# Another order for setup and turn 0 of a fused attention and experts kernel, with the masks of eight heads on GpSimd

## The chip, the cores and the metric

The kernel runs on one core of one Trainium2 chip. The metric is device time in microseconds (us): the median of several executions. A core has TensorE (PE), VectorE (DVE), ScalarE (ACT) and GpSimd (POOL), each with its own queue of instructions, and SyncE (SP), whose queue here issues every transfer. The engines meet only at semaphores.

## What is computed

For 8 batches of 256 tokens of width 128 (`x` is 8 x 256 x 128; the last layer of the reference would pick 8 // 16 = 0 tokens for each of its heads, so that only its layer norm is left):

```python
xn  = ln(x, g_norm);  q = xn @ Wq;  k, v = split(xn @ Wkv)      # 16 heads of 64, one k and v for all
k, v = concat([null_k, k]), concat([null_v, v])
sim = 8 * l2norm(q)*q_scale @ (l2norm(k)*k_scale).T + attn_bias  # attn_bias = small network of the distance
sim = where(causal, -max, sim);  sim = where(mask, sim, -max)
x1  = moe0(ln(softmax(sim) @ v @ Wout, g_out))                   # 8 experts, top 2, and a shared one
x2  = x + x1
out = x2 + (ln(moe1(x2, cond)) * ln_g + ln_b)                     # 8 small experts, top 2, and a shared one
```

What matters for this change: before the first head of batch 0 can be scored, a small network with two layer norms must give the bias by distance. It goes to DRAM and comes back as a table of 16 heads (`bias_all`). Per batch and head, the mask of tokens is added to this table (`bias_b`).

## The kernel before

The program is written out by hand for each engine: setup, then ten turns (b = 0 to 9) of sixteen heads each. Turn b holds the attention of batch b, the preparation of batch b+1 (normalised tokens, queries, keys, their norms), the first experts of batch b-1 and the second layer of batch b-2. Turns 0 and 1 also split the expert weights into a high and a low part, ten pieces, ScalarE the high (`split_hi`) and VectorE the low part (`split_lo`, L1101). At turn 1, head 6, TensorE waits for the last of them (L645).

Each engine runs strictly in the order of its own program. Scores of two heads are made 3 heads ahead (`scores`, L447); VectorE adds the masked bias and takes the minimum (`score_min`, L1114); ScalarE takes the exponential (`exps`, L838); TensorE transposes (`p_transposes`) and multiplies with the values. `scores` of the next pair waits until the reductions of the last one are done (L450).

In setup, the second layer of the bias network (`bias_layer(1, ...)`, L1543) has three places in which other work is put: after the variance, after the gain, and after the hidden step. GpSimd takes inverse roots by `pow` (`inverse_root`), squares q for the norms (`square`, L991) and normalises q (`normalise_q`, L1005). VectorE sums the squares (`sum_squares`, L1194) and makes the inverse norms in nine chained steps (`inverse_norms`, `normalise_k`). The squares have two buffers, so square k waits for sum k-2.

The bias of a head is masked by two additions (`mask_bias`, L284): 257 and 129 columns, since the upper half of the queries needs all keys and the lower half only 128. For batch 0 VectorE does all sixteen heads (`first_masks(p)`, L1175, two heads each; four pairs in setup, four in turn 0 at heads 0, 2, 4 and 6). For batch b+1 GpSimd does head h in turn b once its old bias is read (`batch_mask`, L984), which waits for the mask row of `take_mask(b)`, at head 1 of each turn.

`bank_m` is one PSUM bank with many users in a fixed order (`M_ALL`, L67); in setup some of them have banks of their own (`set_bank`, L341). Queries 0 (`QP0`) come before the keys (`KT`) there, and both use `bank_m`. The statistics of the tokens of batches 2 to 7 (`x_stats(2 * T, B * T)`, L1450) are taken at once at turn 0, head 7.

Of the kernel before, what the change touches and what calls it, by code (L numbers as in the profile page):

```python
# [10 lines left out]
ALU = mybir.AluOpType  # L11
# [98 lines left out]
def m_order(has):  # L110
    return [name for name, part in M_ALL if has[part]]
# [53 lines left out]
def build(nc, x_in, mask_in, split_in, down_in, rows_in, krows_in, cols_in, mats_in, sel_dram, rel_dram, out):  # L165
    with ExitStack() as ctx:
# [150 lines left out]
        batch_bias, mask_ready, first_bias = sem("batch_bias"), sem("mask_ready"), sem("first_bias")  # L317
# [17 lines left out]
        NET0_VAR, X0_VAR, NET1_VAR, X1_VAR, X_VAR = range(1, 6)  # L335
        NET0_ROOT, X0_ROOT, NET1_ROOT, X1_ROOT, X_ROOT = range(2, 7)
        NK_T, NV_T, COND_T0, COND_T1, COND, NULL_OUT = range(1, 7)
        KT_ZEROED, NK_COLUMNS, NV_COPIED, LOGIT, SET = range(1, 6)
        COND_COPIED0, COND_COPIED1 = range(1, 3)

        set_bank = {"Q0": bank_m, "Q1": bank_g, "Q2": bank_u, "Q3": bank_d, "KV": bank_s[0]}  # L341
# [85 lines left out]
        def _(pe):  # L427
# [99 lines left out]
            def k_transposes(b, has):  # L527
                take_m("KT", b, has)
                pe.wait_ge(kn_ready, b + 2)
                for t in range(T):  # L530
                    mm = nc.tensor.transpose(bank_m[:, t * P:(t + 1) * P], kn[:, t, :], ident)
                mm.then_inc(m_full, 1)
# [207 lines left out]
            q_round(3, -1, first)  # L740
            hidden_transposes(1)
            kv_round(-1, first)
# [7 lines left out]
            for half, dst in enumerate((bank_u, bank_g)):  # L750
# [8 lines left out]
            scores(0, 0, m_use("KT", -1, first))  # L759
# [12 lines left out]
        def _(act):  # L772
# [58 lines left out]
            def copy_k(b, has):  # L831
# [3 lines left out]
                nc.scalar.activation(kT[:, SB0:SB0 + P], bank_m[:, 0:P], ACT.Copy,  # L835
# [120 lines left out]
            copy_q_round(1, -1, first)  # L956
            net_tanh(1)
            copy_q_round(2, -1, first)
# [7 lines left out]
            act.wait_ge(set_dve, KT_ZEROED)  # L966
            copy_q(0, 0, -1, first)
            copy_k(-1, first)
# [10 lines left out]
        def _(pool):  # L979
# [42 lines left out]
            def turn(b, has):  # L1022
                for h in range(HEADS):
# [55 lines left out]
        def _(dve):  # L1079
# [34 lines left out]
            def score_min(h, b):  # L1114
# [3 lines left out]
                if b == 0:  # L1118
                    dve.wait_ge(first_bias, h + 1)
                else:  # L1120
                    dve.wait_ge(batch_bias, n - HEADS + 1)
# [243 lines left out]
            def turn(b, has):  # L1365
                att, pre, moe, tail = (has[n] for n in ("att", "pre", "moe", "tail"))
                m, m1 = b - 1, b - 2
                for h in range(HEADS):
# [52 lines left out]
                    if pre:  # L1421
                        if h == 1:
# [23 lines left out]
                    if isinstance(b, int) and b == 0:  # L1446
                        if h in (0, 2, 4, 6):
                            first_masks(HALF // 2 + h // 2)
                        if h == 7:
                            x_stats(2 * T, B * T)  # L1450
                        if h == 10:
                            dve.wait_ge(set_root, X_ROOT)
# [3 lines left out]
                            V.tensor_copy(null_out[:], bank_u[:, 0:D]).then_inc(set_dve, 1)  # L1456

# [69 lines left out]
            def mask_and_key():  # L1527
                null_key()
# [5 lines left out]
            for i in range(2):  # L1534
# [18 lines left out]
            dve.wait_ge(ld_krows, 16)  # L1553
            null = krow("null_bias")
# [79 lines left out]
```

## Time and profile before

| | before |
|---|---|
| median of 3 runs | 596.52 us (594.45 to 598.6) |
| the profiled execution | 597.15 us, span 595.3 us, 12611 instructions |
| PE / DVE / ACT / POOL busy | 519.7 / 425.8 / 319.9 / 258.1 us |
| mean granted clock of TensorE | 0.951 |
| chain that ended last | PE 57%, DVE 23%, issue 10%, ACT 8% |
| TensorE busy, tenths of 40 slices | 2479688899989998999899999999899879988876 |
| granted clock, tenths | 9859868999999999999999998999999999999997 |

The span runs from the first to the last instruction; about 2 us of the execution lie outside of it. A slice is 14.9 us: the first three are setup and the start of turn 0, the sixth is the start of turn 1. Busy is the time in which an instruction of the engine is on record, also where it only waits for a port.

### The profile page before, as it was taken

The page shows a single profiled execution, that of the slowest core. Times are in us where ns is not written, and L with a number is a line of the kernel's source. Part 1 is how long each engine was busy: PE and PEld are TensorE (multiplying, and loading weights), DVE is VectorE, ACT ScalarE, POOL GpSimd, SP SyncE. Part 2 cuts the span into 40 slices and gives each one's busy share as a digit, 9 for nine tenths or more (in the row PEclk, how much of TensorE's full clock was granted, in tenths as well). Part 3 has the DMA queues.
Part 4 walks back from the last instruction along what each step waited for, and adds up shares of the span by engine and source line. Part 5 has one row for each costly group of instructions (what it writes and reads, how often), then busy time and mean ns, then how long its engine had stood idle before and what let it go on. Part 6 is the DMA issues. An engine that isn't in the chain of part 4 may idle for free.

```text
span 595.3 us, 12611 instructions
## 1 busy us (share of the span) xinstructions
PE 519.7 (87%) x4036; PEld 431.4 (72%) x4036; DVE 425.8 (72%) x1746; ACT 319.9 (54%) x1011; POOL 258.1 (43%) x348
## 2 busy tenths in 40 slices
PE   2479688899989998999899999999899879988876
PEld 1246456688877977887778777887788667877865
DVE  4978935696578866796768766985689654764864
ACT  2347675556556575566565655566555644541211
POOL 3619658443651747182835475264718200202000
PEclk9859868999999999999999998999999989999997
DMA  7261230101101021102110210102110211010000
GB/s 200 71 250 43 78 96 23 37 2 27 48 2 36 2 47 37 38 2 46 37 37 1 47 37 3 36 3 46 37 37 1 46 37 35 2 43 4 1 10 9
DMA packets 29921, 23.71 MB, mean 40 GB/s; under 512 B 1752, under 2 KB 27928, under 8 KB 29728
## 3 DMA queue, kind: packets, MB, share of 16 engines
q1 hardware_dynamic: 29856, 22.91, 14.8%
q8 instruction: 33, 0.54, 0.4%
q14 instruction: 32, 0.26, 0.2%
HBM read 21.65 MB, written 1.25 MB: 38 GB/s over the span
## 4 chain that ended last, share of the span: by engine, by line
PE 57%; DVE 23%; issue 10%; ACT 8%; DMA 1%; POOL 0%; DVEq 0%; SPq 0%; ACTq 0%; POOLq 0%
PE bank_s L455 8%; PE bank_d L575 8%; PE bank_m L496 5%; PE bank_pv L479 4%; PE bank_g L430 4%; DVE prob L1126 3%; DVE hid L1296 3%; PE bank_d L604 2%; PE bank_g L432 2%; PE bank_g L431 2%; ACT act_g L863 2%; PE bank_pt L465 2%; ACT prob L844 2%; DVE acc L1319 2%; PE bank_u L430 2%
## 5 line engine op out<-in xcount | busy, mean ns | idle before, releaser
L844 ACT ACTIVATE prob<-prob,s_min 128x129 f32<-128x129 f32 (+1 forms) x256 | 114.3, 451 | 44.5 <-DVE s_min L1126 44.3
L287 POOL TENSOR_TENSOR bias_b<-bias_all,mask_row 128x257 f32<-128x257 f32 x112 | 79.3, 708 | 25.0 <-DVE mask_row L1171 25.0
L1126 DVE CUSTOM_DVE_ANT_0 prob<-bank_s,bias_b 128x129 f32<-128x129 f32 (+1 forms) x256 | 80.7, 353 | 10.8 <-issue 9.4
L853 ACT ACTIVATE probT<-bank_pt 128x384 f32<-128x384 f32 x128 | 62.2, 486 | 38.0 <-PE bank_pt L467 37.6
L575 PE MATMUL bank_d<-down,hid 128*128 128x128 f32 x576 | 77.2, 277 | 2.1 <-DVE acc L1319 1.8
L455 PE MATMUL bank_s<-kT,qT 64*128 64x129 f32 (+1 forms) x512 | 64.8, 374 | 11.8 <-DVE s_min L1126 10.8
L1020 POOL TENSOR_TENSOR oT<-oT,r_rep 128x1024 f32<-128x1024 f32 x16 | 38.2, 2388 | 83.0 <-DMA r_rep<-bias_by_distance 83.0
L575 PEld LDWEIGHTS bank_d<-down,hid 128*128 128x128 f32 x576 | 69.9, 191 | 4.2 <-DVE acc L1319 4.0
L1013 POOL TENSOR_TENSOR qn<-q_raw,rn 128x512 f32<-128x512 f32 x32 | 34.7, 1089 | 87.6 <-DVE rn L1099 87.5
L863 ACT ACTIVATE act_g<-bank_g 128x512 f32<-128x512 f32 x72 | 42.4, 589 | 56.4 <-PE bank_g L432 56.4
L1296 DVE SCALAR_TENSOR_TENSOR hid<-act_g,bank_g 128x512 f32<-128x512 f32 x72 | 49.1, 681 | 32.6 <-ACT act_g L863 31.8
L430 PE MATMUL bank_g<-yT_hi,w_hi 128*128 128x256 f32 x184 | 61.2, 333 | 7.5 <-DVE hid L1296 4.1
L1305 DVE TENSOR_TENSOR hid<-hid,bank_u 128x512 f32<-128x512 f32 x96 | 63.8, 665 | 3.3
L455 PEld LDWEIGHTS bank_s<-kT,qT 64*128 64x128 f32 x512 | 37.2, 203 | 24.3 <-issue 21.5
L430 PE MATMUL bank_u<-yT_hi,w_hi 128*128 128x256 f32 x184 | 52.7, 286 | 0.0
L431 PE MATMUL bank_u<-yT_hi,w_lo 128*128 128x256 f32 x184 | 52.3, 284 | 0.0
L431 PE MATMUL bank_g<-yT_hi,w_lo 128*128 128x256 f32 x184 | 52.2, 284 | 0.0
L432 PE MATMUL bank_g<-yT_lo,w_hi 128*128 128x256 f32 x184 | 52.2, 284 | 0.0
L432 PE MATMUL bank_u<-yT_lo,w_hi 128*128 128x256 f32 x184 | 52.2, 284 | 0.0
L288 POOL TENSOR_TENSOR bias_b<-bias_all,mask_row 128x129 f32<-128x129 f32 x112 | 51.3, 458 | 0.0
L479 PE MATMUL bank_pv<-probT,val 128*64 128x256 f32 x128 | 42.5, 415 | 9.3 <-ACT oT L806 9.3
L430 PEld LDWEIGHTS bank_g<-yT_hi,w_hi 128*128 128x128 f32 x184 | 35.1, 191 | 20.5 <-DVE hid L1296 9.8
(225 smaller groups left out, 1366.2 us busy)
## 6 DMA issues: line engine op xcount, KB each, us to landing
r_rep<-bias_by_distance SPq DMA_DIRECT2D x44, 256.0 KB, 4.0
hid<-in_split SPq DMA_DIRECT2D x9, 295.0 KB, 2.9
bias_all<-bias_by_distance SPq DMA_DIRECT2D x8, 256.0 KB, 4.9
down<-in_down SPq DMA_DIRECT2D x1, 1984.0 KB, 10.6
out<-norm SPq DMA_DIRECT2D x8, 128.0 KB, 3.9
x_sb<-in_x SPq DMA_DIRECT2D x1, 768.0 KB, 8.9
bias_b<-in_split SPq DMA_DIRECT2D x1, 584.0 KB, 6.2
oT<-in_rows SPq DMA_DIRECT2D x1, 384.0 KB, 6.8
```

The lines of the kernel that those rows point to most:

```text
L287: engine.tensor_tensor(bias_b[:, h, SB1:SB1 + S + 1], bias_all[:, h, :], mask[:, SB1:SB1 + S + 1], ALU.add)
L430: nc.tensor.matmul(dst, a_hi, b_hi, start=True, stop=False)
L431: nc.tensor.matmul(dst, a_lo, b_hi, start=False, stop=False)
L432: return nc.tensor.matmul(dst, a_hi, b_lo, start=False, stop=True)
L455: mm = nc.tensor.matmul(bank_s[j][:, at:at + w], q[rows, t * P:(t + 1) * P], kT[rows, at:at + w], start=True, stop=True)
L479: nc.tensor.matmul(low, val[:, 0, :], first[:, 0:S], start=True, stop=False)
L575: mm = nc.tensor.matmul(bank_d[:, t * D:(t + 1) * D], hid[:, h0:h0 + P], dn("w2", e * HC + c), start=(c == 0), stop=(c == HC - 1))
L844: i = nc.scalar.activation(p[:, at:at + w], p[:, at:at + w], ACT.Exp, scale=-1.0, bias=s_min[:, n % PROBS, t:t + 1], accum_out=s_sum[:, t, ...
L853: nc.scalar.activation(probT[:, h % 4, :], bank_pt[:, 0:3 * P], ACT.Copy).then_inc(pt_copied, 1)
L1126: i = V.tensor_tensor_reduce(out=prob[:, n % PROBS, at:at + w], in0=bank_s[h % 2][:, at:at + w], in1=bias_b[:, h, at:at + w], scale=1.0, s ...
L1296: i = V.scalar_tensor_tensor(out=h, in0=act_g[:, 0:w], scalar=1.0, in1=bank_g[:, 0:w], op0=ALU.add, op1=ALU.mult)
L1305: V.tensor_tensor(h, h, bank_u[:, 0:w], ALU.mult).then_inc(u_read, 1)
```

## The change

Eight edits, all in setup, turn 0 and turn 1:

1. GpSimd's squares wait until the second layer's gain is applied (`net_dve`, `TANH1_IN`), and the inverse root of tokens 256 to 511 comes behind the squares, not among them.
2. VectorE: the mask row of batch 0 moves from within the second layer to behind the keys. The null column of the bias table takes the place of the statistics of tokens 256 to 511, and these go behind the bias by distance.
3. TensorE does the key and value round ahead of the hidden transposes, ScalarE the copy of query round 2 ahead of the tanh.
4. The keys are transposed first, into `bank_pt`, and the queries after them; ScalarE copies in that order.
5. GpSimd waits for `kn_ready` before it normalises q.
6. GpSimd masks heads 8 to 15 of batch 0 right behind the normalised queries of batch 0, under a new semaphore `late_bias`.
7. VectorE masks heads 0 to 7 in another order (a pair, two reductions, a pair, the mask row of batch 1, two reductions, the values' shift, the tokens of batch 1, two pairs), and none in turn 0.
8. The statistics at turn 0, head 7 are those of batch 2 alone (2 columns, not 12). The other ten columns move to turn 1: VectorE at head 4, GpSimd's root at head 9, VectorE's wait at head 15.

No instruction of arithmetic is added or removed but one more call of `pow` and of each small chain that comes of cutting the statistics in two.

```diff
 def m_order(has):
-    return [name for name, part in M_ALL if has[part]]
+    names = [name for name, part in M_ALL if has[part]]
+    if not has["att"] and has["pre"]:
+        names.remove("KT")
+        names.insert(names.index("QP0"), "KT")
+    return names
...
-        set_bank = {"Q0": bank_m, "Q1": bank_g, "Q2": bank_u, "Q3": bank_d, "KV": bank_s[0]}
+        set_bank = {"Q0": bank_m, "Q1": bank_g, "Q2": bank_u, "Q3": bank_d, "KV": bank_s[0],
+                    "KT": bank_pt}
...
-            hidden_transposes(1)
             kv_round(-1, first)
+            hidden_transposes(1)
...
+            k_transposes(-1, first)
             q_transposes(0, 0, -1, first)
-            k_transposes(-1, first)
...
-                    if isinstance(b, int) and b == 0 and h == 9:
+                    if b == 0 and h == 9:
+                        pool.wait_ge(set_var, X2_VAR)
+                        inverse_root(x_rstd[:, 2 * T:3 * T], x_var[:, 2 * T:3 * T]).then_inc(set_root, 1)
+                    if b == 1 and h == 9:
                         pool.wait_ge(set_var, X_VAR)
-                        inverse_root(x_rstd[:, 2 * T:B * T], x_var[:, 2 * T:B * T]).then_inc(set_root, 1)
+                        inverse_root(x_rstd[:, 3 * T:B * T], x_var[:, 3 * T:B * T]).then_inc(set_root, 1)
...
+            pool.wait_ge(net_dve, TANH1_IN)
             for k in range(QROUNDS):
                 square(k, -1, first)
-                if k == 1:
-                    pool.wait_ge(set_var, X1_VAR)
-                    inverse_root(x_rstd[:, T:2 * T], x_var[:, T:2 * T]).then_inc(set_root, 1)
+            pool.wait_ge(set_var, X1_VAR)
+            inverse_root(x_rstd[:, T:2 * T], x_var[:, T:2 * T]).then_inc(set_root, 1)
+            pool.wait_ge(kn_ready, 1)
             for g in range(GROUPS):
                 normalise_q(g, -1, first)
+            pool.wait_ge(mask_ready, 1)
+            pool.wait_ge(set_dve, NULL_COLUMN)
+            for h in range(HALF, HEADS):
+                if h % 2 == 0:
+                    pool.wait_ge(bias_loaded[h // 2], 16)
+                mask_bias(nc.gpsimd, h, 0).then_inc(late_bias, 1)
...
-                        if h == 1:
+                        if h == 1 and b > 0:
                             take_mask(b)
...
-                        if h in (0, 2, 4, 6):
-                            first_masks(HALF // 2 + h // 2)
                         if h == 7:
-                            x_stats(2 * T, B * T)
+                            dve.wait_ge(ld_x, 16)
+                            x_stats(2 * T, 3 * T)
...
+                    if b == 1 and h == 4:
+                        x_stats(3 * T, B * T)
+                    if b == 1 and h == HEADS - 1:
+                        dve.wait_ge(set_root, X_ROOT)
...
-            bias_layer(1, mask_and_key, second_stats, lambda: sum_squares(0, -1))
+            bias_layer(1, null_key, null_column, lambda: sum_squares(0, -1))
             sum_squares(1, -1)
-            sum_squares(2, -1)
             dve.wait_ge(net_pe, HW2)
             V.tensor_scalar(rel[:, 0:S], bank_pv[0:HEADS, 0:S], col("b2", HEADS), -1.0, ALU.add,
                             ALU.mult).then_inc(rel_ready, 1)
+            second_stats()
+            sum_squares(2, -1)
...
+            mask_of_first()
...
+            first_masks(0)
+            score_min(0, 0)
+            score_min(1, 0)
+            first_masks(1)
+            take_mask(0)
+            score_min(2, 0)
+            score_min(3, 0)
+            shift_values(0)
             dve.wait_ge(set_root, X1_ROOT)
             normalise_x(0)
-
-            dve.wait_ge(head_lo, 2)
-            first_masks(0)
-            first_masks(1)
-            score_min(0, 0)
-            score_min(1, 0)
             first_masks(2)
-            score_min(2, 0)
-            score_min(3, 0)
             first_masks(3)
```

The line numbers of the new kernel are not those of the old one. On VectorE, in the second layer of the bias network during setup, the old program reads so (`mask_row` is the mask of batch 0, `act_g` the layer's rows, `x_stat` the statistics, `ss` the sums of squares, and `prob` holds the bias by distance, which ends this part):

```order
L1171 SCALAR_TENSOR_TENSOR mask_row<-mask_u,big 128x256 [waits set_big,ld_mask,steps_set]
L1171 SCALAR_TENSOR_TENSOR mask_row<-mask_u,big 128x128
L1481 SCALAR_TENSOR_TENSOR act_g<-act_g,y_mv,y_rstd 128x128 [waits set_root]
L1481 SCALAR_TENSOR_TENSOR act_g<-act_g,y_mv,y_rstd 128x128
L1486 SCALAR_TENSOR_TENSOR act_g<-act_g,oT 128x256 [waits steps_set]
L1499 BN_STATS x_stat<-x_sb 128x6 [waits ld_x1]
...
L1491 SCALAR_TENSOR_TENSOR act_g<-act_g 128x256 [waits net_act]
L1202 TENSOR_REDUCE ss<-sq 128x8 [waits sq_ready]
L1494 COPY acc<-bank_pt 128x256 [waits net_pe]
L1202 TENSOR_REDUCE ss<-sq 128x8 [waits sq_ready] x2
L1547 TENSOR_SCALAR prob<-bank_pv,cols 16x256 [waits net_pe]
```

The new one, at the same place:

```order
L1505 SCALAR_TENSOR_TENSOR act_g<-act_g,y_mv,y_rstd 128x128 [waits set_root,steps_set]
L1505 SCALAR_TENSOR_TENSOR act_g<-act_g,y_mv,y_rstd 128x128
L1510 SCALAR_TENSOR_TENSOR act_g<-act_g,oT 128x256 [waits steps_set]
L1554 SCALAR_TENSOR_TENSOR bias_all<-krows 128x16 [waits ld_krows]
L1515 SCALAR_TENSOR_TENSOR act_g<-act_g 128x256 [waits net_act]
L1223 TENSOR_REDUCE ss<-sq 128x8 [waits sq_ready]
L1518 COPY acc<-bank_pt 128x256 [waits net_pe]
L1223 TENSOR_REDUCE ss<-sq 128x8 [waits sq_ready]
L1575 TENSOR_SCALAR prob<-bank_pv,cols 16x256 [waits net_pe]
L1523 BN_STATS x_stat<-x_sb 128x6 [waits ld_x1]
```

The mask row, the statistics and one sum have left the part ahead of the bias by distance.

On GpSimd, from the normalised queries (`qn`) of batch 0 on, the old program goes to the masks of batch 1, the first of which waits for a reduction (`s_read`):

```order
L1013 TENSOR_TENSOR qn<-q_raw,rn 128x2x256 [waits steps_pre]
L1013 TENSOR_TENSOR qn<-q_raw,rn 128x2x256 x3
L287 TENSOR_TENSOR bias_b<-bias_all,mask_row 128x257 [waits mask_ready,s_read]
L288 TENSOR_TENSOR bias_b<-bias_all,mask_row 128x129
L287 TENSOR_TENSOR bias_b<-bias_all,mask_row 128x257 [waits s_read]
```

The new one has the sixteen additions for heads 8 to 15 of batch 0 between the two (the first and the last are shown):

```order
L1022 TENSOR_TENSOR qn<-q_raw,rn 128x2x256 [waits steps_pre,kn_ready]
L1022 TENSOR_TENSOR qn<-q_raw,rn 128x2x256 x3
L291 TENSOR_TENSOR bias_b<-bias_all,mask_row 128x257 [waits bias_loaded4,set_dve,mask_ready]
L292 TENSOR_TENSOR bias_b<-bias_all,mask_row 128x129
...
L292 TENSOR_TENSOR bias_b<-bias_all,mask_row 128x129
L291 TENSOR_TENSOR bias_b<-bias_all,mask_row 128x257 [waits mask_ready,s_read]
```

So GpSimd's masks start where it stood idle before, and the masks of batch 1 come behind them.

On VectorE, at the end of head 4 of turn 1 (`y_var` belongs to the layer norm behind the attention, `r_sum` to the sums of the softmax), the new program has the ten statistics, where the old one goes from the sum to the reciprocal:

```order
L1176 TENSOR_SCALAR y_var<-y_mv 128x2 [waits steps_norm]
L1223 TENSOR_REDUCE ss<-sq 128x8 [waits sq_ready]
L1523 BN_STATS x_stat<-x_sb 128x6 x10
L1526 BN_AGGR x_mv<-x_stat 128x2 [waits steps_set]
L1526 BN_AGGR x_mv<-x_stat 128x2 x9
L1528 TENSOR_SCALAR x_var<-x_mv 128x10 [waits steps_set]
L1155 RECIPROCAL r_sum<-s_sum 128x2x4x2 [waits p_ready]
```

At head 7 of turn 0 there are two of each instead of twelve.

## Rows read from the trace of the kernel before

**Rows 1.** PE's waits from 32 to 87 us: in total, times, longest

```profile
PE bank_s L455 <- DVE s_min L1126: 4.9, 2, 3.2
```

**Rows 2.** Timeline of VectorE, setup: start, duration, engine, line, operation, [idle before]

```profile
8.97 0.61 DVE L1481 SCALAR_TENSOR_TENSOR act_g<-act_g,y_mv,y_rstd 128x128 f32<-128x128 f32 x2
...
15.57 1.47 DVE L1171 SCALAR_TENSOR_TENSOR mask_row<-mask_u,big 128x256 f32<-128x256 uint8 x2
16.97 1.39 DVE L1481 SCALAR_TENSOR_TENSOR act_g<-act_g,y_mv,y_rstd 128x128 f32<-128x128 f32 x2
...
22.44 0.46 DVE L1547 TENSOR_SCALAR prob<-bank_pv,cols 16x256 f32<-16x256 f32 x1
...
25.78 1.34 DVE L1218 TENSOR_TENSOR kn<-kv_raw,rn 128x128 f32<-128x128 f32 x2
```

**Rows 3.** Timeline of GpSimd, setup

```profile
15.75 2.19 POOL L1003 TENSOR_TENSOR sq<-q_raw 128x512 f32<-128x512 f32 x2
...
25.83 4.25 POOL L1013 TENSOR_TENSOR qn<-q_raw,rn 128x512 f32<-128x512 f32 x4 [2.67 <-DVE rn L1099]
```

**Rows 4.** Windows: length, busy PE, PEld, DVE, ACT, POOL, then PEclk, DMA, GB/s

```profile
70.30:83.40 13.10, 12.04 (x57) 7.68 (x59) 6.81 (x28) 9.19 (x32) 12.56 (x16) 0.50 0.26 69
...
90.40:93.50 3.10, 2.99 (x9) 1.94 (x8) 3.10 (x10) 1.73 (x6) 2.48 (x3) 0.50 0.01 3
```

**Rows 5.** Timeline of TensorE: scores in setup and turn 0

```profile
29.92 1.66 PE L455 MATMUL bank_s<-kT,qT 64*128 64x129 f32 x8 [0.92 <-ACT kT L835]
...
63.88 0.93 PE L455 MATMUL bank_s<-kT,qT 64*128 64x129 f32 x8
...
70.59 1.66 PE L455 MATMUL bank_s<-kT,qT 64*128 64x129 f32 x8 [3.20 <-DVE s_min L1126]
```

**Rows 6.** Timeline of VectorE, then of GpSimd: masks and tokens, turn 0

```profile
30.41 0.42 DVE L287 TENSOR_TENSOR bias_b<-bias_all,mask_row 128x257 f32<-128x257 f32 x1
...
41.40 0.48 DVE L1191 SCALAR_TENSOR_TENSOR xnT_lo<-bank_m,cols,xnT_hi 128x256 fp32r<-128x256 f32 x1 [2.44 <-ACT xnT_hi L793]
...
43.47 0.68 DVE L287 TENSOR_TENSOR bias_b<-bias_all,mask_row 128x257 f32<-128x257 f32 x1
...
45.37 0.50 DVE L288 TENSOR_TENSOR bias_b<-bias_all,mask_row 128x129 f32<-128x129 f32 x1
...
43.13 0.73 POOL L287 TENSOR_TENSOR bias_b<-bias_all,mask_row 128x257 f32<-128x257 f32 x1 [13.05 <-DVE mask_row L1171]
...
45.69 0.69 POOL L287 TENSOR_TENSOR bias_b<-bias_all,mask_row 128x257 f32<-128x257 f32 x1
```

**Rows 7.** Timeline of VectorE: score reductions of heads 0, 2, 12 and 13

```profile
32.58 0.28 DVE L1126 CUSTOM_DVE_ANT_0 prob<-bank_s,bias_b 128x129 f32<-128x129 f32 x1
...
35.60 0.28 DVE L1126 CUSTOM_DVE_ANT_0 prob<-bank_s,bias_b 128x129 f32<-128x129 f32 x1 [0.73 <-issue]
...
66.39 0.29 DVE L1126 CUSTOM_DVE_ANT_0 prob<-bank_s,bias_b 128x129 f32<-128x129 f32 x1
...
69.80 0.28 DVE L1126 CUSTOM_DVE_ANT_0 prob<-bank_s,bias_b 128x129 f32<-128x129 f32 x1
```

**Rows 8.** Timeline of VectorE, then of GpSimd: statistics of turn 0

```profile
61.47 2.40 DVE L1499 BATCH_NORM_STATS2 x_stat<-x_sb 128x6 f32<-128x128 f32 x12
63.91 0.91 DVE L1502 BATCH_NORM_AGGREGATE x_mv<-x_stat 128x2 f32<-128x6 f32 x12
...
65.10 2.28 POOL L982 TENSOR_TENSOR x_rstd<-x_var,minus_half 128x12 f32<-128x12 f32 x1 [5.01 <-DVE x_var L1504]
```

**Rows 9.** Timeline of VectorE, TensorE and GpSimd: turn 1, heads 5 to 9

```profile
104.25 0.26 DVE L1134 RECIPROCAL r_sum<-s_sum 128x16 f32<-128x16 f32 x1 [0.43 <-ACT prob L844]
...
107.38 0.75 DVE L1105 TENSOR_TENSOR w_lo<-hid,w_hi 128x578 fp32r<-128x578 f32 x1
...
108.19 0.33 PE L465 MATMUL bank_pt<-mats,prob 128*128 128x128 f32 x1 [1.32 <-DVE w_lo L1105]
...
126.91 1.15 POOL L1013 TENSOR_TENSOR qn<-q_raw,rn 128x512 f32<-128x512 f32 x1 [14.19 <-DVE rn L1099]
```

More of the change, by code:

```diff
@@ L316, in build @@
         kn_ready, val_ready = sem("kn_ready"), sem("val_ready")
-        batch_bias, mask_ready, first_bias = sem("batch_bias"), sem("mask_ready"), sem("first_bias")
+        batch_bias, mask_ready = sem("batch_bias"), sem("mask_ready")
+        first_bias, late_bias = sem("first_bias"), sem("late_bias")
         s_full, s_read, p_ready = sem("s_full"), sem("s_read"), sem("p_ready")
@@ L333, in build @@
         TANH0_IN, HS0, HT0_COPIED, TANH1_IN, HS1, HT1_COPIED = range(1, 7)
-        NET0_VAR, X0_VAR, NET1_VAR, X1_VAR, X_VAR = range(1, 6)
-        NET0_ROOT, X0_ROOT, NET1_ROOT, X1_ROOT, X_ROOT = range(2, 7)
+        NET0_VAR, X0_VAR, NET1_VAR, X1_VAR, X2_VAR, X_VAR = range(1, 7)
+        NET0_ROOT, X0_ROOT, NET1_ROOT, X1_ROOT, X2_ROOT, X_ROOT = range(2, 8)
         NK_T, NV_T, COND_T0, COND_T1, COND, NULL_OUT = range(1, 7)
-        KT_ZEROED, NK_COLUMNS, NV_COPIED, LOGIT, SET = range(1, 6)
+        KT_ZEROED, NULL_COLUMN, NK_COLUMNS, NV_COPIED, LOGIT, SET = range(1, 7)
         COND_COPIED0, COND_COPIED1 = range(1, 3)
-        set_bank = {"Q0": bank_m, "Q1": bank_g, "Q2": bank_u, "Q3": bank_d, "KV": bank_s[0]}
+        set_bank = {"Q0": bank_m, "Q1": bank_g, "Q2": bank_u, "Q3": bank_d, "KV": bank_s[0],
+                    "KT": bank_pt}
         @block.sync
@@ L527, in k_transposes @@
             def k_transposes(b, has):
-                take_m("KT", b, has)
+                dst = set_bank["KT"] if b == -1 else bank_m
+                if b != -1:
+                    take_m("KT", b, has)
                 pe.wait_ge(kn_ready, b + 2)
                 for t in range(T):
-                    mm = nc.tensor.transpose(bank_m[:, t * P:(t + 1) * P], kn[:, t, :], ident)
+                    mm = nc.tensor.transpose(dst[:, t * P:(t + 1) * P], kn[:, t, :], ident)
                 mm.then_inc(m_full, 1)
@@ L740, in _ @@
             q_round(3, -1, first)
+            kv_round(-1, first)
             hidden_transposes(1)
-            kv_round(-1, first)
             pe.wait_ge(net_dve, HT1_COPIED)
@@ L755, in _ @@
                 mm.then_inc(set_pe, 1)
+            k_transposes(-1, first)
             q_transposes(0, 0, -1, first)
-            k_transposes(-1, first)
             pe.wait_ge(set_dve, NK_COLUMNS)
-            scores(0, 0, m_use("KT", -1, first))
+            scores(0, 0, m_use("QP0", -1, first))
             q_transposes(1, 0, -1, first)
@@ L956, in _ @@
             copy_q_round(1, -1, first)
+            copy_q_round(2, -1, first)
             net_tanh(1)
-            copy_q_round(2, -1, first)
             copy_q_round(3, -1, first)
@@ L966, in _ @@
             act.wait_ge(set_dve, KT_ZEROED)
+            copy_k(-1, first)
             copy_q(0, 0, -1, first)
-            copy_k(-1, first)
             copy_q(1, 0, -1, first)
@@ L1117, in score_min @@
                 dve.wait_ge(s_full, n + 1)
-                if b == 0:
+                if b == 0 and h < HALF:
                     dve.wait_ge(first_bias, h + 1)
+                elif b == 0:
+                    dve.wait_ge(late_bias, h - HALF + 1)
                 else:
@@ L1525, in null_key, with null_column, mask_of_first @@
                 chain.link(V.tensor_reduce(ss[:, NSUM - 1:NSUM], nk_sq[:, 0:DH], AX, ALU.add))
-            def mask_and_key():
-                null_key()
+            def null_column():
+                dve.wait_ge(ld_krows, 16)
+                null = krow("null_bias")
+                V.scalar_tensor_tensor(out=bias_all[:, :, S], in0=null, scalar=-2.0, in1=null, op0=ALU.mult,
+                                       op1=ALU.add).then_inc(set_dve, 1)
+            def mask_of_first():
                 dve.wait_ge(ld_mask, 16)
@@ L1552, in _ @@
             normalise_k(-1)
-            dve.wait_ge(ld_krows, 16)
-            null = krow("null_bias")
-            V.scalar_tensor_tensor(out=bias_all[:, :, S], in0=null, scalar=-2.0, in1=null, op0=ALU.mult, op1=ALU.add)
             chain.link(V.tensor_tensor(nk_scale, kscale[:], rn[:, NSUM - 1:NSUM], ALU.mult))
```

10 lines of the change are left out of this document (5 added, 5 removed).

## Prediction

> **What bounds the kernel now.** I read the waits of TensorE first: between 32 and 87 us two waits for VectorE's reductions make 4.9 us, the longest 3.2 [rows 1]. From turn 1's second half to the last turn it is busy nearly all the time, so a change in setup, turn 0 or early turn 1 moves the end by as much as it moves the point where that stretch begins. The change touches nothing later, so I followed the timeline from setup to turn 1, head 6. The reader is to see four things in the rows. First, VectorE instructions with two inputs in SBUF stretch when GpSimd runs: the two-piece subtraction at L1481 takes 0.61 us at 8.97 us and 1.39 us at 16.97 us, where GpSimd squares [rows 2, 3]. Second, the scores of turn 0 cost 1.66 us at half clock and 0.93 us at full clock [rows 4, 5]. Third, TensorE waits 3.20 us for VectorE before the scores at 70.59 us, and its clock is low from 70.3 to 83.4 us [rows 4, 5]. Fourth, in turn 1 it waits for the split of the last weight piece.
>
> **Setup.** The mask of batch 0 leaves the place between the second variance and its normalisation: 1.40 us from its start at 15.57 to the next at 16.97. With the squares held back the subtraction takes 0.61 instead of 1.39: 0.78 us. The statistics of tokens 256 to 511 go behind the bias table: 0.9 us. That is 3.1 us less before the table at 22.44 [rows 2]. Against it stand the tanh behind the third query copy (0.2) and a lock wait of the hidden step, which now meets the first square (0.45; bounds 0 and one square, 1.1) [rows 3]. The table is ready 2.4 us earlier, near 20.5, and its eight loads land as much earlier; no first mask waits for them.
>
> The squares start at 16.9 instead of 15.75, but run on without the root between them. The last three sums follow the statistics, so the norms end about 0.9 us earlier: the keys start at 24.9 instead of 25.78. GpSimd waits for them, so they run alone: about 0.5 us, not 1.34. The first normalised queries start at 25.4 instead of 25.83 [rows 2, 3]. Key transposes (0.7), two copies (0.8) and the query's own transposes and copy (26.5 to 27.65) end together near 27.7. The first scores start there instead of at 29.92: 2.2 us earlier [rows 5].
>
> **Masks of heads 0 to 7, now beside GpSimd.** This is the term that decides most. Alone, two heads on VectorE take 1.08 us: the eight instructions of four heads fill 30.41 to the reduction at 32.58, 0.27 us each [rows 6, 7]. With GpSimd on masks too they take 2.40 us, from 43.47 to the end of the fourth at 45.87; GpSimd then needs 1.28 us a head, its first mask at 43.13 and that of its third head at 45.69 [rows 6]. So an instruction of VectorE with two inputs in SBUF costs about 0.62 us beside GpSimd's masks, and about one GpSimd instruction, 1.06 us, beside its query normalisation (four in 4.25) [rows 3]. Before, heads 0 to 7 were masked when GpSimd was idle, from 30.41 on. Now GpSimd normalises from 25.4 to 29.7 and goes straight on with heads 8 to 15, to about 39.4, and then the masks of batch 1.
> - The mask of batch 0, from 25.9, ends at 27.7, then the copy; the first two heads end near 31.0. The first score reduction starts there, not at 32.58: 1.6 us earlier [rows 7].
> - Two further heads and the mask of batch 1 (6 instructions, 3.7 us) stand before the third reduction. It starts at 32.15 + 3.7 = 35.8, not 35.60 [rows 7]: the gain is gone. ScalarE takes probabilities in order, so everything of turn 0 hangs on this one.
> - Then the values' shift, two normalised tokens and eight masks (11 instructions, 6.8 us from 36.95) end at 43.8. The low part of the tokens, at 41.40 before [rows 6], stands behind them and the query rounds wait for it: 2.4 us late. The bounds are 0 (instructions at their prices alone end before 41.4) and 5.6, below.
>
> **Turn 0.** Four pairs of masks leave it, one at its price alone, three beside GpSimd: 8.3 us of VectorE. Between the low part at 41.40 and the scores at 63.88 TensorE waits for no reduction (both waits of [rows 1] lie outside), so I cost these at nothing. Their cover is TensorE's own row of transposes, query rounds and values; without it they would be a gain of up to 8.3 us. The 2.4 us stay up to the scores at 63.88, now 66.3. Behind them VectorE did bound: twelve statistics from 61.47 and 63.91 (to 64.85) and the norms held the reduction until 66.39, while its scores were ready at 64.8 [rows 5, 7, 8]. Of the statistics two of twelve stay, 0.9 us, and end before the scores do; the reduction starts at 67.25, 0.9 late. The second half of the norms has no large root of GpSimd (2.28 us [rows 8]) beside it: 0.6 us. The next reduction, 69.80 before, starts at 70.05, and its scores at 70.85 instead of 70.59 [rows 5, 7].
>
> **The clock.** TensorE's gap there was 3.20 us, from 67.4; now it ends its values at 69.8 and goes on at 70.85, so the gap is 1.05 us. In the stretch before, the granted clock fell to 1.2 GHz in that gap and stayed until 83.4 [rows 4, 5]. I take it that it does not fall with a third of the gap. Two pairs of scores with their transposes and values then cost about 0.73 us less in scores alone (1.66 to 0.93, three times, the third partly) and about as much again in the rest. ScalarE's copies become the limit; followed copy by copy, the second transposition of sums comes 3.2 us earlier. Its round trip through DRAM and GpSimd's scaling lead straight to the out-projection of turn 1. So turn 1 starts 3.2 us earlier. If the clock falls anyhow, it starts about when it did.
>
> **Turn 1.** The ten other statistics stand behind the sum of squares in head 4. By the rows of the twelve they cost 10/12 of 3.4 us, 2.9 us [rows 8]. VectorE had 0.43 us idle before 104.25, the rest delays the split at 107.38, for which TensorE waited 1.32 us already at 108.19 [rows 9]. So 2.4 us lie on the path, with 0.5 either way from a lock met or missed. The root of ten columns on GpSimd (about 1.9 us) lies in its idle 14.19 us before 126.91 [rows 9] and costs nothing; without that cover 1.9 us.
>
> **Sum:** setup -2.2, masks +4.6 (to 2.4 late), statistics and root out of turn 0 -2.1 (to 0.3 late), clock and its knock-on -3.5, statistics in turn 1 +2.4: -0.8 us. Against the profiled execution (597.15 with a span of 595.3) this is 596.35; against the median of the runs, 596.52, it is 595.7, which I forecast.
>
> **A rule beside it.** The rows of the masks show both engines slowed, and together 1.20 and 1.28 us a head. The Trainium skill ("SBUF — State Buffer", Who interferes with whom) says that a VectorE instruction with two SBUF inputs and a GpSimd instruction that reads SBUF take a shared port in turn, whole instruction by whole instruction. The trace agrees in the order (VectorE's ends follow GpSimd's), but not in the full sum of both durations. By that sum the time would be that of the second rival, and the rule speaks against giving GpSimd masks while VectorE masks too.
>
> **The rivals.**
> - The clock falls all the same. For it: it is low again from 90.4 to 93.5 [rows 4], behind a wait of TensorE for the low part of turn 1's tokens that was no 3.2 us either. Against it: the gap here is shorter still. Price: 3.2 us back, 598.9.
> - Slower: the masks block each other wholly. A head each then costs up to 1.28 + 0.54 = 1.82 us instead of 1.24 [rows 6], an instruction 0.29 more; six and eleven of them are 4.9 us, 600.6 with the clock kept. It decides once eight masks, shift and tokens end later than 41.4, where the low part was. Against it speak the rows at 43.47.
> - Faster: VectorE wins the port, and its masks cost what they cost alone. The third reduction then comes at 32.3, 3.3 us earlier, the low part of the tokens as well, the head-12 reduction 1.5 more, and with the clock the sum is about -6.2 us: 590.3. For it: GpSimd starts its masks when the loads of heads 8 to 15 have landed, perhaps later. Against it: every overlap in the rows was paid.
> - The statistics in turn 1 hide, because VectorE's work there is shortened by less lock waiting: -2.4 us, 593.3. Against it is TensorE's wait for the split.
>
> **How the numbers follow.** Forecast 0.40, clock falls 0.20, full block 0.12, masks alone 0.10, hidden statistics 0.18. The range from 591.3 to 600.7 takes in all but the masks-alone end and what lies past a full block with a fallen clock (603.8). About 1%, 6 us, is what a measurement of this kernel can tell from no change. Faster by more needs the masks alone or two of the good cases together: 0.12. Slower by more needs a full block and a fallen clock: 0.07. The rest, 0.81, is the same.
>
> **What would show it.** Bias table near 20.5, first scores near 27.7; mask instructions of VectorE between 31 and 44 us at a mean near 0.6 us; third reduction at 35.8; low part of the tokens near 43.8; a gap of about 1 us before the fourth-last scores of turn 0 and full clock after it; the second sums near 79; statistics of 2.9 us in turn 1 with a TensorE wait near 3.7 us behind the last split. I am wrong if the masks run at 0.3 us each, if ScalarE needs the third reduction less than I think, or if TensorE does not wait in turn 1.

## The result and the profile after

The changed kernel took 599.58 us (median of 14 runs, 597.01 to 605.9) against 596.2 us of the kernel before beside it (14 runs): ratio 1.0071, 95% interval 1.0039 to 1.0103, some 4 us slower. Run again (next section) it was 1.0065, 1.0043 to 1.0088. The forecast was a gain of 0.8 us. Its profiled execution took 605.9 us, the longest of its runs; the second one, 598.2 us, is read beside it. The totals on the page hardly differ from before:

```profile
span 604.1 us, 12615 instructions
PE 523.0 (87%) x4036; PEld 436.1 (72%) x4036; DVE 428.1 (71%) x1731; ACT 319.2 (53%) x1011; POOL 267.1 (44%) x365
```

So I read it place by place. VectorE's timeline from setup to the low part of the tokens, the rows that answer to [rows 2, 6, 7]:

```profile
18.49 1.23 DVE L1515 SCALAR_TENSOR_TENSOR act_g<-act_g 128x256 f32<-128x256 f32 x1 [1.07 <-ACT act_g L789]
...
21.38 0.47 DVE L1575 TENSOR_SCALAR prob<-bank_pv,cols 16x256 f32<-16x256 f32 x1
...
26.25 0.49 DVE L1239 TENSOR_TENSOR kn<-kv_raw,rn 128x128 f32<-128x128 f32 x2
...
29.32 1.06 DVE L291 TENSOR_TENSOR bias_b<-bias_all,mask_row 128x257 f32<-128x257 f32 x1
...
32.64 0.28 DVE L1147 CUSTOM_DVE_ANT_0 prob<-bank_s,bias_b 128x129 f32<-128x129 f32 x1
...
36.19 1.36 DVE L1192 SCALAR_TENSOR_TENSOR mask_row<-mask_u,big 128x256 f32<-128x256 uint8 x2
37.48 0.28 DVE L1147 CUSTOM_DVE_ANT_0 prob<-bank_s,bias_b 128x129 f32<-128x129 f32 x1
...
44.92 0.47 DVE L1212 SCALAR_TENSOR_TENSOR xnT_lo<-bank_m,cols,xnT_hi 128x256 fp32r<-128x256 f32 x1
```

The bias by distance (`prob<-bank_pv`, at 22.44 us before) is 1.06 us earlier, the first reduction no earlier, the third 1.88 late, the low part 3.52 late (41.40 before). The eight masks from 40.29 to 44.92 take 0.58 us each. Part of this belongs to the one execution: TensorE's first transposes stood at 11.46 us, at 11.10 before, and its clock rose 5.5 us behind them, 4.2 before. Counted from these transposes, the second execution has the bias by distance at 8.93 us (11.34 before), the low part at 32.50 (30.30) and the head-4 reduction at 32.90 (30.71): 2.4 early, 2.2 late, 2.2 late.

The end of turn 0 and turn 1, TensorE first, then VectorE, for [rows 5, 8, 9]:

```profile
72.72 0.93 PE L461 MATMUL bank_s<-kT,qT 64*128 64x129 f32 x8 [1.11 <-DVE s_min L1147]
...
109.59 0.48 PE L471 MATMUL bank_pt<-mats,prob 128*128 128x128 f32 x1 [4.44 <-DVE w_lo L1124]
```

```profile
102.28 2.02 DVE L1523 BATCH_NORM_STATS2 x_stat<-x_sb 128x6 f32<-128x128 f32 x10
104.33 0.77 DVE L1526 BATCH_NORM_AGGREGATE x_mv<-x_stat 128x2 f32<-128x6 f32 x10
...
108.79 0.75 DVE L1124 TENSOR_TENSOR w_lo<-hid,w_hi 128x578 fp32r<-128x578 f32 x1
```

The gap in turn 0 is 1.11 us and the scores behind it run at 2.4 GHz (0.93 us); from 74.98 us on the granted clock is at 1.2 GHz for 3.4 us, where before it was there for 13.7. The gap in turn 1 is 4.44 us, and behind it the scores' transposes take 0.48 us instead of 0.33. The windows of both kernels behind that gap (columns as in [rows 4]), after and then before:

```profile
108.20:119.00 10.80, 9.40 (x46) 7.97 (x46) 4.13 (x22) 2.87 (x9) 4.44 (x6) 0.54 0.01 2
```

```profile
108.20:117.30 9.10, 8.81 (x73) 7.69 (x74) 4.66 (x20) 4.67 (x15) 4.37 (x8) 1.00 0.14 37
```

The granted clock is at 1.2 GHz in nearly all of the first and at 2.4 in the second: 46 matmuls in 10.8 us, where before had 73 in 9.1. The reductions of turn 1 serve as marks. Those of head 6 and head 10 are, after and then before:

```profile
98.11 0.29 DVE L1147 CUSTOM_DVE_ANT_0 prob<-bank_s,bias_b 128x129 f32<-128x129 f32 x1
...
122.40 0.29 DVE L1147 CUSTOM_DVE_ANT_0 prob<-bank_s,bias_b 128x129 f32<-128x129 f32 x1
```

```profile
99.81 0.29 DVE L1126 CUSTOM_DVE_ANT_0 prob<-bank_s,bias_b 128x129 f32<-128x129 f32 x1
...
117.34 0.29 DVE L1126 CUSTOM_DVE_ANT_0 prob<-bank_s,bias_b 128x129 f32<-128x129 f32 x1
```

Head 6 was 1.70 us early, head 8 1.07 late (105.67, 104.60), head 10 5.06 late. From head 6 to head 10 the kernel lost 6.8 us. The second execution lost 6.8 in the same stretch (97.13 to 121.46, 24.33 against 17.53).

The delay does not stay as it is to the end. From the first transposes of each execution, the first one was 4.7 us late at the start of turn 2 and 8.4 late at the end; the second one was 4.0 late at the start of turn 2 and 1.0 late at the end. The last turns differ by several us between executions, with the clock, so single executions show where time goes in this stretch, and the medians say what the change costs.

### The profile page after: what moved, and what is told of

The parts are those of the page before. It is cut to its first block, busy times and chain, and to the rows that moved or that the text cites. A ratio compares the mean times of both kernels' runs of the same rounds, so it can differ in the third digit from the quotient of the medians.

```text
span 604.1 us, 12615 instructions
## 1 busy us (share of the span) xinstructions
PE 523.0 (87%) x4036; PEld 436.1 (72%) x4036; DVE 428.1 (71%) x1731; ACT 319.2 (53%) x1011; POOL 267.1 (44%) x365
## 3 DMA queue, kind: packets, MB, share of 16 engines
HBM read 21.65 MB, written 1.25 MB: 38 GB/s over the span
## 4 chain that ended last, share of the span: by engine, by line
PE 56%; DVE 20%; issue 10%; ACT 8%; DVEq 0%; POOL 0%; ACTq 0%; POOLq 0%
PE bank_d L583 8%; PE bank_s L461 8%; PE bank_m L502 5%; PE bank_pv L485 4%; PE bank_g L436 4%; DVE prob L1147 3%; DVE hid L1317 3%; PE bank_g L438 2%; PE bank_g L437 2%; ACT prob L853 2%; PE bank_d L612 2%; ACT act_g L872 2%; PE bank_pt L471 2%; PE bank_u L436 2%; PE bank_u L437 2%
## 5 line engine op out<-in xcount | busy, mean ns | idle before, releaser
L291 POOL TENSOR_TENSOR bias_b<-bias_all,mask_row 128x257 f32<-128x257 f32 x120 | 84.8, 706 | 12.1 <-DVE mask_row L1192 12.1
L461 PE MATMUL bank_s<-kT,qT 64*128 64x129 f32 (+1 forms) x512 | 63.4, 368 | 10.5 <-DVE s_min L1147 9.8
L292 POOL TENSOR_TENSOR bias_b<-bias_all,mask_row 128x129 f32<-128x129 f32 x120 | 54.2, 451 | 0.0
L461 PEld LDWEIGHTS bank_s<-kT,qT 64*128 64x128 f32 x512 | 36.4, 199 | 23.0 <-issue 21.1
```

The source lines that it names most:

```text
L291: engine.tensor_tensor(bias_b[:, h, SB1:SB1 + S + 1], bias_all[:, h, :], mask[:, SB1:SB1 + S + 1], ALU.add)
L461: mm = nc.tensor.matmul(bank_s[j][:, at:at + w], q[rows, t * P:(t + 1) * P], kT[rows, at:at + w], start=True, stop=True)
```

## Experiments

All ratios are to the kernel before on the same chip, with 95% intervals. "Head 2" and "head 4" are heads of turn 1.

**The ten statistics in head 2 instead of head 4.**

```diff
-                    if b == 1 and h == 4:
+                    if b == 1 and h == 2:
                         x_stats(3 * T, B * T)
```

> The changed kernel, with its ten moved statistics at head 2 of turn 1 instead of head 4. Clock theory: the loss comes from the 2.9 us that VectorE spends in head 4 ahead of the last weight split, since TensorE then waits 4.4 us and falls to the low clock for another 10 us. At head 2 VectorE has nothing to do (3.95 us idle behind it), so the wait falls back to about 1.3 us or less, the clock stays, and the time falls by about 5 us against the changed kernel: a ratio to the kernel before near 0.997. Mask theory: the loss comes from the masks of turn 0 that block each other; then the place of the statistics matters little and the ratio stays near 1.006.

594.83 us, 1.0024 (0.9998 to 1.0049). One line gives back some 2.6 us, half of the 5 that the clock theory wanted. TensorE's wait for the last split is 2.42 us, not 4.44 and not the 1.3 expected; the clock still falls behind it.

**The changed kernel with all twelve statistics back in turn 0** (x_stats(2 * T, B * T) in head 7, one root).

> The changed kernel with edit 8 undone: all twelve statistics at head 7 of turn 0 again. Clock theory: the split wait of turn 1 goes back to about 1.3 us, but the 3 to 4 us by which the masks make turn 0 late are no longer won back, since VectorE again holds the reduction of head 12 and the clock falls in that gap. Turn 1 begins about 4 us late: a ratio near 1.006. If edit 8 is harmful on balance, the ratio is below that of the changed kernel; I expect the two within 0.3%.

598.61 us, 1.0083 (1.0044 to 1.0121). Beside 1.0071 and 1.0065 no worth of the statistics part can be told in the changed kernel: 0.7 to 1.1 us, inside the intervals. Setup and masks together then cost 0.83%, 4.9 us, where the prediction's terms give 2.4. The wait for the last split was 2.42 us, not 1.3, and the clock fell behind it. The first reduction stands at 30.55 us, 20.19 behind the first transposes (21.48 before): setup does gain.

**The kernel before with the statistics part alone**, the ten in head 4.

> The kernel before with edit 8 alone (two statistics at head 7 of turn 0, ten at head 4 of turn 1). Clock theory: turn 0 gains 2.1 us and about 2 to 3 more by the clock; turn 1 loses 2.4 us and 3.7 more by the low clock behind a wait near 4 us: a ratio between 0.999 and 1.003. Mask theory: with no masks on GpSimd edit 8 is a pure gain, 0.993 to 0.996.

593.27 us, 0.9995 (0.9967 to 1.0023). Turn 1's head 6 comes 5.36 us early, head 10 only 1.25: what turn 0 gains is mostly given back in the same stretch, at a wait of 3.82 us.

**The changed kernel, TensorE kept busy ahead of the last split.**

```diff
+                        for _ in range(24):
+                            nc.tensor.transpose(bank_g[:, 0:P], ident, ident)
                         pe.wait_ge(lo_split, PIECES)
```

> The changed kernel with 24 transposes of the identity into a bank that is free, ahead of TensorE's wait for the last split in turn 1 (2.7 us of work, result unused). Clock theory: TensorE's gap of 4.4 us is cut to about 1.7, the clock stays at its upper level behind it, and the 3.7 us between the wait and the first reduction of head 10 go: a ratio near 1.000. If the delay behind the wait has another cause than the clock, the ratio stays near 1.006.

596.51 us, 1.0031 (1.0003 to 1.0058). The wait left behind the 24 transposes is 1.82 us and the window behind it is at full clock:

```profile
107.40:116.00 8.60, 8.27 (x69) 7.15 (x69) 4.15 (x19) 4.22 (x13) 4.45 (x6) 1.00 0.10 29
```

Head 6 to head 10 takes 20.7 us, not 24.3. So of the 6.8 us lost there about 3.6 are the clock. The ratio is 0.34 to 0.40% under that of the changed kernel, no more than the intervals leave open; that the whole kernel is faster with this empty work is likely, not shown, and the 1.000 that the clock theory wanted was not reached.

**The changed kernel once more.**

> The changed kernel once more, unaltered, so that the three runs beside it are read against it on the same chip. Every theory: ratio to before 1.004 to 1.010. Its profiled execution also says whether the first score reduction at 32.64 us belongs to the change or to that one execution: the other kernels with the same setup had it at 30.5. Theory 'setup gains 2 us': 30.5 here too. Rival 'setup gains nothing': near 32.6.

598.93 us, 1.0065 (1.0043 to 1.0088). The first reduction is at 31.39 us, 20.20 behind the first transposes: the 32.64 of the first profile was that execution's.

**Masks part undone, statistics in head 2.** VectorE masks heads 8 to 15 in turn 0, batch 1's mask is taken in head 1.

```diff
-            for h in range(HALF, HEADS):
...
-                mask_bias(nc.gpsimd, h, 0).then_inc(late_bias, 1)
-            take_mask(0)
+                        if h in (0, 2, 4, 6):
+                            first_masks(HALF // 2 + h // 2)
```

> The changed kernel with the ten statistics in head 2 of turn 1, and the whole part on masks undone: VectorE masks heads 8 to 15 in turn 0 and takes batch 1's mask in head 1, as before; setup keeps its new order. Theory 'the masks of heads 8 to 15 on GpSimd, beside VectorE's own, cost 3 us or more': VectorE's masks of the second pair take 0.27 us an instruction instead of 0.6, third reduction near 33.4 us instead of 35.4, low part of the tokens near 40 instead of 42.8, and the ratio to before is 0.990 to 0.996, at least 0.006 under the kernel that differs only in its masks (1.0024). Rival 'the masks are neutral, because VectorE is relieved later in turn 0': ratio 1.000 to 1.004.

587.74 us, 0.9875 (0.9844 to 0.9906): the fastest of all, more gain than expected, 1.5% under the kernel that has the masks part besides. Third reduction at 33.53, low part at 39.34:

```profile
33.53 0.29 DVE L1139 CUSTOM_DVE_ANT_0 prob<-bank_s,bias_b 128x129 f32<-128x129 f32 x1 [0.73 <-issue]
...
39.34 0.48 DVE L1204 SCALAR_TENSOR_TENSOR xnT_lo<-bank_m,cols,xnT_hi 128x256 fp32r<-128x256 f32 x1 [0.63 <-ACT xnT_hi L801]
```

**GpSimd's masks held until VectorE's are done**, statistics in head 2.

```diff
             pool.wait_ge(set_dve, NULL_COLUMN)
+            pool.wait_ge(first_bias, HALF)
```

> The changed kernel with the ten statistics in head 2 of turn 1, and GpSimd's masks of heads 8 to 15 held until VectorE has ended its own (a wait for the eighth of them). Nothing else differs, so each engine executes the same instructions. Theory 'it is the overlap that costs': VectorE's last twelve masks take 0.27 us each, third reduction near 33.4 us, low part near 40, GpSimd's eight masks at 1.1 us each from about 38 to 47, before head 8 wants its own at 54; ratio 0.990 to 0.996. Rival 'the overlap costs nothing that lasts': as without the hold, 1.000 to 1.004. Second rival 'GpSimd is then late': its squares start past 46.8 instead of 45.1, and the norms in heads 11 and 12 wait for them; ratio over 1.004.

596.33 us, 1.0001 (0.9973 to 1.0028). The overlap theory missed, and the ratio is in the rival's range. The head-4 reduction does come 9.22 us behind the first (12.70 without the hold), then a split is caught:

```profile
52.73 5.55 DVE L1125 TENSOR_TENSOR w_lo<-hid,w_hi 128x590 fp32r<-128x590 f32 x1
```

GpSimd ran from 39.07 to 57.66 without a gap, and the split ended 0.6 us behind that, at 58.28. Elsewhere this instruction takes 0.77 us.

**Before with the statistics part alone, in head 2.**

> The kernel before with one part of the change alone, the ten statistics out of turn 0 (and the root of their columns), but in head 2 of turn 1 and not in head 4. With them in head 4 it was 0.9995. Theory 'the relief in turn 0 gains 3 to 5 us, and head 4 gives it back, through TensorE's wait for the last split': in head 2 VectorE has 1 to 2 us of slack ahead of that split, so TensorE's wait is 1 to 2 us shorter than the 3.8 us of head 4 and its clock keeps up; ratio 0.992 to 0.997. Rival 'there is no slack, the place does not matter': 0.998 to 1.001.

589.35 us, 0.9903 (0.9882 to 0.9924), 0.9% under its twin with head 4. The wait for the split is 1.18 us. More gain than either theory gave it, though the clock did fall behind that wait in the profiled execution, which the theory had not expected: head 6 to head 10 took 21.1 us, hardly less than the 21.6 of its twin. So the gain of the median is measured, and this trace does not show that it comes from that stretch.

**Held masks with a gap:** GpSimd waits ahead of its mask of head 4 for the first split.

```diff
+                    if b == 0 and h == 4:
+                        pool.wait_ge(lo_split, 1)
```

> The kernel with held masks (1.0001), and GpSimd in turn 0 waits ahead of its mask of head 4 until VectorE has ended its first split. In the run without this wait that split took 5.55 us, 52.73 to 58.28, in which GpSimd ran one instruction behind the other without a gap; elsewhere a split takes 0.77 to 1.02. Theory 'with the overlap of masks gone, what is left of the loss is this one blocked split': it takes 0.8 to 1.9 us here, the reduction of head 8 starts near 54, not at 58.97, and the ratio is 0.989 to 0.994. Rival 'what is left lies in the longer setup order itself': the split is short, but the ratio stays at 0.998 or above. Second rival 'another split is caught in its place': an instruction of VectorE of over 3 us stands between 54 and 62 us.

594.75 us, 0.9979 (0.9947 to 1.0012). The split takes 1.43 us and head 8's reduction starts at 53.88, as its theory said, but the time is that of the first rival (0.9979 lies just under its bound). Its reason, a loss in the new setup order, does not hold: setup alone gains (below). In the trace the reduction of turn 0's head 10 is at 62.74, at 59.06 in the kernel before. TensorE's scores behind head 7 still waited (1.71 us) for reductions queued behind GpSimd's late first square, and they ran at half clock (1.66 us for scores). So in this execution holding the masks moves the loss from VectorE's masks to GpSimd's squares.

**Masks part undone and nothing else** (statistics in head 4).

> The changed kernel with its part on masks undone and nothing else: the statistics stay in head 4 of turn 1. Theory 'the masks cost what two kernels that differ in them alone have shown (0.9875 with, 1.0024 without)': 0.0149 less than the changed kernel's 1.007, so 0.990 to 0.994. Theory 'head 4 gives back what the rest gains': TensorE waits 3.5 to 4.5 us for the last split as in the changed kernel, where head 2 had 1.3. Rival 'masks and statistics are one loss, each alone is harmless': 0.986 to 0.989.

592.81 us, 0.9968 (0.9943 to 0.9992), above the 0.990 to 0.994 expected. The masks part costs 0.97% in the change as made (1.0065 to 0.9968, some 5.8 us), less than the 1.49% it costs with the statistics in head 2. The wait in turn 1 is 4.43 us and the window behind it wholly at half clock, so neither is due to the masks:

```profile
103.80:113.00 9.20, 9.20 (x44) 7.91 (x46) 2.68 (x14) 2.72 (x8) 4.43 (x6) 0.50 0.01 2
```

**Setup part alone.**

> The kernel before with the setup part of the change alone: squares behind the second norm, keys first on their own bank, mask of batch 0 and second statistics later. Masks and statistics of turn 0 as before. Prediction's own step: first reduction of scores 1.6 to 2.2 us earlier than before, measured from the first transposes of the execution. As turn 0 then ends in the same wait for VectorE, theory 'the gain goes through to the end': ratio 0.995 to 0.998. Rival 'the statistics in turn 0 take it back, the low clock's stretch begins when it did': 0.999 to 1.002.

592.1 us, 0.9934 (0.9909 to 0.9959): a gain of 2.4 to 5.4 us, a little more than the theory gave it. In the profiled execution TensorE's wait for the last split was 1.32 us, as in the kernel before, and yet the clock fell: head 6 to head 10 took 21.3 us, not 17.5.

**Batch 1's mask back in head 1,** GpSimd's masks kept, statistics in head 2.

```diff
-            take_mask(0)
-                        if h == 1 and b > 0:
+                        if h == 1:
```

> The changed kernel with the ten statistics in head 2 of turn 1 (1.0024) and the mask of batch 1 taken in head 1 again, not ahead of the third reduction; GpSimd still masks heads 8 to 15 from setup's end. It stood 1.36 us long right ahead of the third reduction. Theory 'all that stands ahead of the third reduction is on the path': it starts near 34.1 us instead of 35.4, and the reduction of head 4 as much earlier; ratio 0.999 to 1.001. Rival 'the low part of the tokens decides and is no earlier': third reduction earlier, head 4's not, ratio 1.001 to 1.004.

590.14 us, 0.9908 (0.9871 to 0.9944), 1.2% under its twin (1.0024): far more than either theory gave, and most of what undoing the whole masks part brings (1.49%). GpSimd's timeline, then VectorE's:

```profile
42.71 0.73 POOL L291 TENSOR_TENSOR bias_b<-bias_all,mask_row 128x257 f32<-128x257 f32 x1 [3.21 <-DVE mask_row L1192]
```

```profile
39.91 0.42 DVE L291 TENSOR_TENSOR bias_b<-bias_all,mask_row 128x257 f32<-128x257 f32 x1
...
41.95 0.61 DVE L1192 SCALAR_TENSOR_TENSOR mask_row<-mask_u,big 128x256 f32<-128x256 uint8 x2
```

GpSimd now stops after heads 8 to 15 (39.5) because batch 1's mask is not there, and VectorE's last masks and the mask itself (0.61 us, 1.36 in the changed kernel) run alone. First to head-4 reduction takes 9.95 us, 12.70 with the mask early. At turn 1's head 6, counted from the first transposes, that has become 2.0 us; at head 10 it is 6.3, since there the wait for the split was 1.32 us, not 2.42, and the clock stayed up, which it did not in the twin's execution.

## Why the prediction was wrong

By its own steps, with "early" and "late" against the kernel before, from the first transposes of each execution:

- **Setup -2.2: right in mechanism.** The bias by distance came 2.4 us earlier in the second execution, as forecast (1.4 in the first). The first scores stood 18.6 to 19.4 us behind the first transposes in three executions with the old setup, at 16.9 to 17.9 in eleven with the new (medians 18.83 and 17.18): 1.6 us, 2.2 forecast. The first reduction came 1.3 earlier (20.2, 21.48), 1.6 forecast. The keys took 0.49 us (0.5 forecast). The part by itself gave 0.66%, 3.9 us, with an interval from 2.4 to 5.4: a little above its term.
- **Masks +4.6, to 2.4 late: right where the step looked, too small for the whole kernel.** An instruction beside GpSimd's masks took 0.58 us (0.62 forecast), first to third reduction 4.85 us (4.8 forecast), and the low part of the tokens and the head-4 reduction were 2.2 late. Undone in the change as made, the part gave 5.8 us. But with the statistics in head 2 it gave 8.9 (1.0024 to 0.9875), and with them in turn 0 also 8.9 (1.0083 to 0.9934). What the step passed over is that batch 1's mask ahead of the third reduction also released GpSimd to go on masking beside VectorE: putting it back gave 7 of the 8.9. The traces follow 2.0 us of that to turn 1; the rest went with a shorter wait for the split and a clock that stayed up, seen in one execution of each, and its cause is open.
- **Four pairs of masks out of turn 0, nothing: right.** Head 4 to head 12 took 24.07 us, 23.98 with the pairs back in. Over all executions but the two with held masks it took 23.1 to 24.6 without the pairs and 22.6 to 24.6 with them.
- **Statistics and clock in turn 0, -2.1 and -3.5: right in mechanism, the size in part luck.** The gap was 1.11 us (1.05 forecast), the scores behind it at full clock, with one short fall behind them, and turn 1's head 6 was 2.8 early in the second execution (3.2 forecast). The kernel before with this part and the head-2 place gained 0.97%, 5.8 us, where the two terms make 5.6. But kernels that differ in this part alone have head 6 earlier by 4.7 us without the rest of the change, by 5.1 with the setup part and by only 2.4 in the changed kernel. There the kernel with the statistics left in turn 0 already had head 6 0.4 early where the terms ahead make 2.4 late: behind the same gap of 3.20 us its clock was low for 6.8 us, for 13.7 in the kernel before. Two errors of the sum cancel in the 2.8.
- **"Statistics in turn 1 +2.4": this step failed.** VectorE's side was as forecast: the statistics fill 102.28 to 105.10, 2.8 us (2.9 forecast), and head 6 to head 8 took 2.8 us longer. TensorE's wait was 4.44 us where I had said near 3.7, 3.1 more than before and not 2.4. And the step counted this wait as idle time alone. Behind it TensorE ran at 1.2 GHz, and from the end of the wait to the reduction of head 10 it took 12.8 us, 9.15 before: 3.7 more. The term is +6.8. The place of the statistics tells in three comparisons: two heads forward gave 0.9903 for 0.9995, 0.9875 for 0.9968, and 1.0024 for 1.0065 to 1.0071. The share of the clock is told by this table of the 14 profiled executions, in which the stretch behind the wait does the same work each time:

| TensorE's wait for the last split, in us | granted clock behind it | end of the wait to head 10's reduction, in us |
|---|---|---|
| 1.32 (before) | 2.4 GHz | 9.15 |
| 1.17, 1.31, 1.32, 1.32 (held with gap, held, masks undone and batch 1's mask back with head 2) | 2.4 GHz | 9.21 to 9.22 |
| 1.82 (filled) | 2.4 GHz | 9.22 |
| 1.18, 1.32 (before with head 2, setup alone) | 1.2 GHz for 10.2 us | 12.91 |
| 2.42 (changed with head 2) | 1.2 GHz for 10.2 us | 12.38 |
| 2.42 (changed, statistics in turn 0) | 1.2 GHz for 6.8 us | 11.42 |
| 3.82 (before with head 4) | 1.2 GHz for 3.4 us | 10.76 |
| 4.44, 4.43, 4.43 (changed, again, masks undone) | 1.2 GHz for 10.2 us | 12.81 to 12.91 |

With the clock up this stretch takes 9.2 us after a wait of any length here, with the clock down up to 3.7 more. The clock fell behind each of the six waits of 2.42 us and more, but also behind two of the seven of 1.17 to 1.32. So the long wait went with a fall every time and, once filled, with none; but a fall can come without it.

With +6.8 in place of +2.4 the sum is +3.6 us; the medians differ by 3.4 and the ratio stands for 4.2. That this fits so well is partly luck: setup and masks without the statistics part cost 4.9 us where their terms make 2.4, and the statistics part was worth about 1 us where its terms make 3.2. I had asked whether the clock falls in the gap of turn 0, where the change shortens it, and had a rival for that; I did not ask it of the gap that the change lengthens. The rows had shown what to fear: a gap of 3.20 us with a low clock behind it [rows 4, 5], and I forecast one of 3.7.

The rivals: the clock stayed up behind the gap of turn 0 for the scores and fell for 3.4 us behind them; the masks did not block each other wholly, VectorE did not get through untouched, and the statistics did not hide. The Trainium skill ("SBUF — State Buffer", Who interferes with whom) has the two engines take the shared port in turn. The masks side by side stayed under that sum (0.58 us an instruction), but the split of 5.55 us that ended 0.6 us behind GpSimd's row of instructions agrees with an engine that is locked out.

## What to carry to other kernels

Work moved out of one wait must be priced where it lands as a wait of TensorE too: once for the gap, and once for the work behind the gap at half clock, as a rival with a chance of its own whenever a gap grows (here 3.1 us and 3.7). Look for a place where the receiving engine has slack before the next thing TensorE wants; the same move two heads earlier was worth 0.9% more, 0.4% in the changed kernel. And an input that is made ready early is also a start signal: taking batch 1's mask early let GpSimd run on beside VectorE's masks, where the late mask holds it back. The setup order and the statistics in head 2, without the masks part, gave 587.74 us, 0.9875 of the kernel before.

## What was not expected of the hardware

- A gap of 1.2 to 1.3 us at the same place did not decide the clock (table above): it stayed up behind five of them and fell behind two, one of them of 1.32 us as in the kernel before. Behind 3.82 us it fell for a shorter stretch than behind 1.18. The window of the setup-only kernel behind its 1.32 us:

```profile
106.20:115.00 8.80, 8.80 (x42) 7.57 (x44) 2.27 (x9) 2.72 (x9) 4.31 (x8) 0.50 0.01 2
```

One profiled execution of each kernel can't say how often either comes. What tips it is open.
- Over the executions of one kernel the time follows the mean granted clock: over all 13 sets of runs together, each taken from its own mean, 1 us more at the low level (from the mean granted clock) goes with 0.33 us more of time (correlation 0.81). The medians of the clock were 0.9535 for the changed kernel and 0.965 for the fastest.
- VectorE's split stretched to 5.55 us beside a GpSimd that never paused, and took 1.43 us when GpSimd waited once.
- In setup TensorE's rise to 2.4 GHz came between 3.5 and 6.4 us behind its first transposes in different executions, though the program up to these transposes is the same; with the new setup order the first scores spread over 1.0 us.
